# Layer 0 of a two-layer graph network: the sum step two turns behind, the dense chunks three in two turns

### What does this kernel compute?

```python
def layer0(x, src, dst, ew, Wk, bk, Wq, bq, Wv, bv, rel_att, rel_msg):   # 50000 nodes, 25000 edges, dim 128, 8 heads
    k, q, v = ((x @ W.T + b).reshape(N, H, dk) for W, b in ((Wk, bk), (Wq, bq), (Wv, bv)))
    att = ((q[dst] + ew[:, None, None] * rel_att[None]) * k[src]).sum(-1) / sqrt(dk)
    val = jnp.einsum('ehd,hdk->ehk', v[src], rel_msg)
    e = jnp.exp(att - segment_max(att, dst)[dst])
    w = e / segment_sum(e, dst)[dst]
    return relu(segment_sum(w[..., None] * val, dst).reshape(N, D))
...
x = layernorm(x + layer0(x, src, dst, ...))          # edges are sorted by dst
x = layernorm(x + layer1(x, ..., src, dst, edge_type))
```

### Which lines change?

PE and ACT take their part of a sum step at turn i + 2 where DVE took it at turn i (before: i + 1); in the drain it stays i + 1. The dense chunks are planned by a table: up to turn 23 two chunks in even turns and one in odd ones, from turn 25 on one in each odd turn; the last is loaded in turn 43 (before: 45). DVE finishes a chunk's scale at the start of its turn, before queries and scores (before: after them). Small statistics buffers of the dense chunks go from two to four; the chunk's own buffers stay three. The clearing of `delta_table` moves 20 turns back, to turns 20 to 68.

```diff
+XM = 4
+CLEAR_FROM = 20
+def plan_dense():
+    plan, d = {}, LEAD
+    for i in range(NG):
+        n = 2 - i % 2 if i < FIRST_STEP else i % 2
+        if d < NG and n:
+            plan[i] = tuple(range(d, min(d + n, NG)))
+            d += n
+    assert d >= NG
+    return plan
+DENSE_AT = plan_dense()
-LAST_TURN = STEP_TURNS[-1] + 1
+TURNED_AT = [i + (2 if i + 2 < NG else 1) for i in STEP_TURNS]
+TURNED = {i: k for k, i in enumerate(TURNED_AT)}
+LAST_TURN = TURNED_AT[-1]
...
 # SyncE
-                    clear(i)
...
-                if XS + i < NG:
-                    load_x(XS + i)
+                for d in DENSE_AT.get(i, ()):
+                    load_x(d)
+                if 0 <= i - CLEAR_FROM < NG:
+                    clear(i - CLEAR_FROM)
...
 # PE
-                if STEP_AT.get(i - 1) is not None and STEP_AT[i - 1] <= SMALL_STEPS:
-                    sum_step(i, STEP_AT[i - 1])
+                if TURNED.get(i) is not None and TURNED[i] <= SMALL_STEPS:
+                    sum_step(i, TURNED[i])
...
 # ACT
-                k, d = STEP_AT.get(i - 1), i - 1 + LEAD
+                k, spread = TURNED.get(i), DENSE_AT.get(i - 1, ())
-                if spread:
+                for d in spread:
                     x_deviation(d)
...
-                if spread:
+                for d in spread[:1]:
                     x_normalise(d, 0, CH // 2)
                 if turned:
                     copy_sums(k - 2, G)
-                if spread:
+                for d in spread[:1]:
                     x_normalise(d, CH // 2, CH)
+                for d in spread[1:]:
+                    x_normalise(d, 0, CH)
...
 # DVE
             for i in range(LAST_TURN):
+                for d in DENSE_AT.get(i - 1, ()):
+                    x_scales(d)
                 if i < NG:
                     queries(i)
                     scores(i, 0)
                     scores(i, 1)
-                if LEAD <= i - 1 + LEAD < NG:
-                    x_scales(i - 1 + LEAD)
...
-                if i + LEAD < NG:
-                    x_measure(i + LEAD)
+                for d in DENSE_AT.get(i, ()):
+                    x_measure(d)
```

More of the change, by code:

```diff
@@ L535 @@
 STEP_AT = {i: k for k, i in enumerate(STEP_TURNS)}
-LAST_TURN = STEP_TURNS[-1] + 1
+TURNED_AT = [i + (2 if i + 2 < NG else 1) for i in STEP_TURNS]
+TURNED = {i: k for k, i in enumerate(TURNED_AT)}
+LAST_TURN = TURNED_AT[-1]
+assert len(TURNED) == len(STEP_AT)
 assert len(STEP_TURNS) == NG + DRAIN and all(PIECE_ENDS[piece_of(k)] <= i for k, i in enumerate(STEP_TURNS[:NG]))
@@ L545, in ends_before @@
 def ends_before(i, e):
-    return i + sum(STEP_TURNS[g + 2 * (1 - e)] + 1 <= i - 2 for g in range(NG))
+    return i + sum(TURNED_AT[g + 2 * (1 - e)] <= i - 2 for g in range(NG))
 def sums_before(g):
-    return min(STEP_TURNS[g + 2] + 3, NG) + g
+    return min(TURNED_AT[g + 2] + 2, NG) + g
 def hots_before(g):
-    return min(STEP_TURNS[g] + 3, NG) + g
+    return min(TURNED_AT[g] + 2, NG) + g
 def flow0(nc, m):
@@ L582, in flow0 @@
         xin = sb("xin", [P, XS, CH, D])
[L583 to L587, removed]
+        x_st = sb("x_st", [P, XM, CH, 6])
+        x_mv = sb("x_mv", [P, XM, 3, CH])
+        x_sd = sb("x_sd", [P, XM, CH])
+        x_rstd = sb("x_rstd", [P, XM, CH])
+        x_shift = sb("x_shift", [P, XM, CH])
         tops = sb("tops", [P, 2, HEADS, W])
@@ L862, in x_deviation @@
                 act.wait_ge(x_stats, d + 1)
-                nc.scalar.activation(x_sd[0:x_part(d), d % 2, :], x_mv[0:x_part(d), d % 2, 1, :], ACT.Sqrt,
+                nc.scalar.activation(x_sd[0:x_part(d), d % XM, :], x_mv[0:x_part(d), d % XM, 1, :], ACT.Sqrt,
                                      bias=m["eps_col"][0:x_part(d), :], scale=1.0 / D).then_inc(x_sd_ready, 1)
@@ L871, in x_normalise @@
                     last = nc.scalar.activation(xin[0:np, s, j, :], xin[0:np, s, j, :], ACT.Identity,
-                                                bias=x_shift[0:np, d % 2, j:j + 1], scale=x_rstd[0:np, d % 2, j:j + 1])
+                                                bias=x_shift[0:np, d % XM, j:j + 1], scale=x_rstd[0:np, d % XM, j:j + 1])
                 if j1 == CH:
@@ L918, in _ @@
             for i in range(LAST_TURN + 1):
-                k, d = STEP_AT.get(i - 1), i - 1 + LEAD
+                k, spread = TURNED.get(i), DENSE_AT.get(i - 1, ())
                 turned = k is not None and within(k - 2) is not None
-                spread = LEAD <= d < NG
                 if i + 1 < NG:
@@ L971, in x_measure @@
                 dve.wait_ge(x_in[s], 16 * (d // XS + 1))
-                if d >= 2:
-                    dve.wait_ge(x_normed, d - 1)
-                row_stats(nc, link, x_st[:, d % 2, :, :], x_mv[:, d % 2, :, :], np, xin[:, s, :, :], CH)\
+                if d >= XM:
+                    dve.wait_ge(x_normed, d - XM + 1)
+                row_stats(nc, link, x_st[:, d % XM, :, :], x_mv[:, d % XM, :, :], np, xin[:, s, :, :], CH)\
                     .then_inc(x_stats, 1)
             def x_scales(d):
-                e, np = d % 2, x_part(d)
+                e, np = d % XM, x_part(d)
                 dve.wait_ge(x_sd_ready, d + 1)
```

### Where does the old version spend its time?

The page is one execution under the profiler, slowest core; times in us unless marked ns, Lnnn a source line. Parts: engine busy times, 40 slices in busy tenths (PEclk is TensorE's granted clock), DMA queues, the critical chain, the costliest instruction groups (busy, mean ns, idle before and its releaser), DMA issues. The chain is left out here.

```text
span 1835.8 us, 27251 instructions
## 1 busy us (share of the span) xinstructions
PE 1407.4 (77%) x7121; PEld 1027.0 (56%) x7121; DVE 1336.5 (73%) x5582; ACT 850.2 (46%) x2251; POOL 1110.3 (60%) x1198
## 2 busy tenths in 40 slices
PE   1796787688767584660799999999999948788872
PEld 0565565466655474650466666666666636566662
DVE  6456657757577897950678878787888947988883
ACT  1455555455555363540233333333334315777774
POOL 3777777665652777776636666666667525544450
PEclk9989989677777555555799999999999967878885
DMA  3777777766765374540334444444444326878872
GB/s 105 231 231 236 242 232 247 220 206 215 238 193 168 115 227 135 176 155 32 99 93 128 117 126 128 130 130 131 123 129 136 103 93 232 273 256 273 261 252 85
DMA packets 215600, 316.64 MB, mean 172 GB/s; under 512 B 27002, under 2 KB 131782, under 8 KB 215472
## 3 DMA queue, kind: packets, MB, share of 16 engines
q1 hardware_dynamic: 169496, 207.29, 36.5%
q0 software_dynamic: 31488, 56.69, 11.9%
q10 hardware_dynamic: 14488, 51.22, 7.0%
HBM read 168.82 MB, written 154.13 MB: 176 GB/s over the span
## 5 line engine op out<-in xcount | busy, mean ns | idle before, releaser
L656 POOL DMA_INDIRECT gathered_f<-in_x,gather_idx x392 | 374.2, 955 | 193.9 <-issue 110.4
L1384 PE MATMUL ps_p_g<-bases_sb_g,gathered_t_g 128*128 128x512 f32 x784 | 373.8, 597 | 1.4 <-DVE odd_g L1613 0.9
L1613 DVE SCALAR_TENSOR_TENSOR even_g<-ps_p_g,coef,even_g 128x128 f32<-128x128 f32 x588 | 205.6, 350 | 106.1 <-ACT odd_g L1465 105.6
L1297 POOL DMA_INDIRECT delta_table<-rows,scatter_idx x197 | 198.4, 1007 | 121.2 <-DVE rows L1608 67.1
L1312 POOL DMA_INDIRECT gathered_g<-x_table,gather_idx x196 | 188.8, 963 | 118.2 <-PE ps_t_g L1367 60.2
L665 POOL DMA_INDIRECT x_table<-rows,scatter_idx x197 | 200.3, 1017 | 90.3 <-issue 63.4
L1990 POOL TENSOR_TENSOR rows<-rows,a_all_o 128x256 f32<-128x256 f32 x196 | 144.3, 768 | 176.4 <-DMA rows<-delta_table 153.1
L1464 ACT ACTIVATE even_g<-ps_p_g,coef 128x128 f32<-128x128 f32 x196 | 72.2, 368 | 322.0 <-PE ps_p_g L1384 301.0
L871 ACT ACTIVATE xin_f<-xin_f,x_shift_f,x_rstd_f 128x128 f32<-128x128 f32 (+1 forms) x392 | 157.6, 485 | 136.2 <-DVE x_shift_f L981 132.9
L1613 DVE SCALAR_TENSOR_TENSOR odd_g<-ps_p_g,coef,odd_g 128x128 f32<-128x128 f32 x588 | 204.2, 347 | 0.0
L1384 PEld LDWEIGHTS ps_p_g<-bases_sb_g,gathered_t_g 128*128 128x128 f32 x784 | 133.1, 191 | 99.5 <-issue 86.6
(11 more groups left out here) (353 smaller groups left out, 2997.4 us busy)
## 6 DMA issues: line engine op xcount, KB each, us to landing
sums_table<-rows SPq DMA_DIRECT2D x98, 256.0 KB, 3.4
xin_f<-in_x SPq DMA_DIRECT2D x48, 512.0 KB, 4.3
x_table<-xin_f ACTq DMA_DIRECT2D x48, 512.0 KB, 3.7
delta_table<-rows SPq DMA_DIRECT2D x48, 512.0 KB
xg_g<-x_table SPq DMA_DIRECT2D x48, 512.0 KB
rows<-x_table SPq DMA_DIRECT2D x48, 512.0 KB, 5.0
rows<-delta_table SPq DMA_DIRECT2D x48, 512.0 KB, 6.4
out<-rows ACTq DMA_DIRECT2D x48, 512.0 KB, 6.6
```

Source lines behind the costliest of these rows:

```text
L656: nc.gpsimd.indirect_dma_start(out=ends[:, s, e, j, :], out_offset=None, in_=m["x"][:, :], in_offset=bass.IndirectOffsetOnAxis(ap=gather_i ...
L1297: nc.gpsimd.indirect_dma_start(out=m["delta_table"][:, :], out_offset=bass.IndirectOffsetOnAxis(ap=scatter_idx[:, col:col + 1], axis=0), i ...
L1384: mm(ps_p[:, j % 2, half, :, :], ends_t[:, i % 2, j * P:(j + 1) * P], bases_sb[:, half * 512:(half + 1) * 512], start=True, stop=True).the ...
L1613: return stt(out, ps_p[:, j % 2, b // 4, b % 4, :], coef[:, t, b:b + 1], out, ALU.mult, ALU.add)
```

### How fast was the old version?

| | |
|---|---|
| median of three runs (lowest, highest) | 1829.82 us (1823.67, 1831.95) |
| profiled execution, its span | 1837.49 us, 1835.8 us |
| gathers of layer 0 (L656 on POOL) | 392, 374.2 us busy, mean 955 ns, 193.9 us idle before them |
| scatters of layer 0 (L665 on POOL) | 197, 200.3 us busy, mean 1017 ns, 90.3 us idle before them |
| gathers with sum steps (322 to 552 us of the span) | DVE busy 153.7 us, ACT 120.6 us, POOL 140.8 us of 230 us |
| gathers without sum steps (92 to 322 us) | DVE busy 148.3 us, ACT 125.8 us, POOL 174.2 us of 230 us; DMA 0.76 to 0.79 busy |
| last gather issued, first scatter issued (at, in the span) | 570.26 us, 597.81 us |

### What happened to the run time?

The kernel now needs 2.3% less time.

The kernel after took 1784.67 us (median of 4 runs, 1780.96 to 1790.08) against 1830.88 us (4 runs, 1823.67 to 1832.62): a ratio of 0.9769, 95% interval 0.9745 to 0.9792, 46 us off. The two profiled executions, 1837.49 and 1782.81 us, lie 54.7 us apart: the one of before took longer than any of the four runs of its kernel, the one of after a little less than the median of its own.

A forecast was written before the change was run, and what follows sets the result against it. The prediction took layer 0 to be bound by POOL's issue. It summed 37 + 25 - 5 - 4 = 53 us off 1829.8, about 1777 us, range 1753 to 1812.

The forecast's parts named there:

- POOL's issue is the bound: Layer 0: a gather takes 0.955 us of POOL plus 0.30 us of issue, eight making a turn of about 10 us.
- Two turns of distance let DVE finish the step before PE and ACT reach it: Turns with sum steps: most of POOL's 47.1 us wait for PE's transposes goes, 10 us left; minus 37 us.
- the wait of PE for DVE's small products: Sum step: PE, in order, waits for DVE's small_out of the same step (32.1 us), so POOL waits for PE's transposes.
- The last chunk goes two turns earlier: After the last gather: POOL's 26.6 us wait for the last dense chunk's store is removed; minus 25 us.
- I give back 5 us: Drain: scatters start closer behind DVE's steps, with 24.4 us slack at the end and clears beside the loads; 5 us lost.
- I allow 4 us of new stalls: Early turns: three chunks in two turns through three buffers cost 4 us of new stalls.
- The way to slower that I named: Early turns: chunk buffers held up by DVE's weights delay transposes through in-order queues; 1857 us; slower by over 0.5%: 0.09.
- since the scale now comes first: Early turns: ACT's waits for the chunk's scale (62.1 us) shrink; no saving of its own in the sum.
- The bytes stay level, clears making room: Early turns: bytes moved stay level despite more chunks, because the clears make room; no time given.

### Why was the prediction right, and where it was not?

The forecast was 1777 us, faster; measured were 1784.67 us, 46 us less than before, inside the forecast's range of 1753 to 1812. The sum came out near, but one of its causes was wrong and one of its terms far too small. That it came near is in part luck: 11 us too little for the wait for PE and 14 us too little for new stalls nearly cancel.

The main cause: two waits on POOL, whose indirect DMAs bound layer 0, are gone. The wait of the gathers for PE's transposes went from 49.5 to 1.5 us, the wait of the scatters for the store of the last dense chunk from 26.6 us to none. 18.1 us came back as waits for the saves of gathered rows (6.7 to 24.8 us) and 3.2 us in the drain, which gives 53 us; from the first gather of layer 0 to the first of layer 1 the two profiled executions differ by 52 us. Both waits go with the dense plan (the chunks' new places, their scale first, the clears moved), with or without the second turn of distance between DVE and the other two engines (with one turn 5.1 and 0.8 us are left). That POOL's issue is the bound was right: 0.95 us and 0.30 us between two, unchanged.

- **"Two turns of distance let DVE finish the step before PE and ACT reach it", minus 37 us: the cause was wrong, the size too small.** I left 10 us of the wait of POOL for PE; 48 us went. With only PE and ACT moved to two turns behind DVE, chunks as before, 28.8 us of the wait stayed and the kernel took 1810.0 us.

  With the dense plan, but PE and ACT one turn behind as before, 5.1 us stayed and it took 1790.8 us, which is most of the gain. With the scales put back late in that kernel, 2.2 us stayed. So the plan is enough for this wait: there no chunk is measured behind a step on DVE, and ACT has none between the parts of a step. In the kernel before, the copy that PE needs stood on ACT behind half a chunk's normalising, and 5.75 us passed from the step's square root to that copy in one such turn; with the plan and one turn of distance it was 3.0 us. The plan also halves the chunks of the late turns, and whether their places or their number did it was not tested.

  In the kernel after, the second turn of distance puts the chunk on ACT back between the parts of the step; the chunk's scale is ready by then, it is 3.95 us there, and POOL's wait stays away.

  I read the wait of PE for DVE's small products, 32.1 us from 360 to 620 us, as the cause. It was a place where the delay showed, and I read its size wrongly too: 19.3 us of it fall behind the last gather (571 to 620 us). Taking the chunk's work out of the same queues removes 44 us of POOL's wait, the distance alone 21 us. What the distance is worth once the chunks have moved is not settled (1790.8 and 1784.7 us, with overlapping intervals).
- **"The last chunk goes two turns earlier", minus 25 us: right.** The 26.6 us of POOL's wait for the store are gone, and stay gone with the distance taken back (0.8 us); with the distance alone 25.3 us of it stayed.
- **"I give back 5 us" in the drain: right in size.** The scatters wait 3.5 us for ACT's rows there, before 0.3 us. Whether the clears beside the drain are the reason was not tested.
- **"I allow 4 us of new stalls" in the early turns: the term that was mis-sized.** It measured 18 us. The way to slower that I named, three buffers and in-order queues, was there in kind, but it did not go through PE's transposes, nor did DVE or ACT run out of time (DVE was 73% and ACT 66% busy from 100 to 300 us, before 65% and 55%). SyncE issues loads and saves in one order; a load that waited for a free chunk buffer stood in front of the next save (SyncE waited 190.6 us for chunk stores in 210 us, before 125.5 us), and POOL waits for that save before it reuses the buffer. With only SyncE's loads moved behind the next save, the waits for saves were 5.2 us, nothing came in their place, and the kernel took 1769.3 us. The Trainium skill, on the page "Perfetto Trace Analysis", section "DMA Instruction — HWDGE (DVE, Sync)", draws a DMA's semaphore wait on the lane of the sequencer that issues it; this trace agrees, with a save that starts at 232.18 us, right behind a load that had waited and ends at 232.14 us.
- **ACT's waits for the chunk's scale shrink, "since the scale now comes first": right, and worth more than I gave it.** ACT's early wait for the scale (62.1 us) is gone, though part of it moved: ACT waits 27 us longer for the chunk's measured rows, and DVE 24.9 us for ACT's square root. With DVE's finishing of the scale moved to the start of the turn and nothing else, the kernel before took 1797.6 us, with POOL's wait for PE at 21.1 us. I had no term for it in the late turns.
- **"The bytes stay level, clears making room": level they are** (from 100 to 300 us 224 to 247 GB/s before, 211 to 230 after). Whether room was needed is open: with the clears back beside the gathers the kernel took 1792.7 us, and the interval overlaps that of the change.

The parts do not add up: of POOL's 83.1 us of waits (for PE, the saves, the last store and ACT's rows) the second turn of distance alone takes 20.5 us, the earlier scale alone 34.8 and the dense plan with late scales 25.4 in net, 80.7 in all, while together they take 53.3. They cut at the same waits.

### What carries over to other kernels?

When an engine in order serves two streams, look at what stands in its queue in front of the work that the bound engine waits for: here, taking the other stream's work out of the turns with a step (and so half of it out of the late turns) cut the wait for PE from 49.5 to 5.1 us without any greater distance between the engines. A queue that issues DMAs is such a queue too: put a transfer that the bound engine needs (a save that frees its buffer) in front of a prefetch that may have to wait for space. And before two parts of a change are added up in a forecast, ask whether they remove the same wait.

### What did the runs show of the hardware?

The issue of an indirect gather did not feel the other transfers: from 100 to 300 us its mean was 947 ns in the kernel after, with the DMA engines 0.67 to 0.74 busy, and 944 ns with the clears back beside the gathers, where they were 0.80 to 0.83 busy. TensorE's granted clock rose where its stalls went: the stretches from 350 to 400 us before and after (columns: stretch, us; busy us and count of PE, its weight loads, DVE, ACT, POOL; granted clock, DMA share, GB/s):

```profile
350.00:400.00 50.00, 31.50 (x148) 24.02 (x149) 29.52 (x130) 22.90 (x60) 29.10 (x32) 0.69 0.62 191
```

```profile
350.00:400.00 50.00, 38.01 (x234) 27.68 (x235) 38.12 (x161) 25.91 (x64) 37.81 (x41) 1.00 0.70 215
```

Before, with gaps in which PE waited for the step, it had 0.69 of the 2.4 GHz on average, a mix of that level and 1.2 GHz; after, it had 2.4 GHz throughout. A little of POOL's wait hung on it: in a turn of the kernel before, the four transposes that ended a wait of 5.40 us took 1.09 us at 1.2 GHz (392.27 us; granted clock 0.50), where four took 0.63 us at 2.4 GHz in the kernel after (379.07 us). What the clock was worth in all was not measured. In the early turns, where the waits for saves came, it fell: from 100 to 300 us stretches of 50 us had 0.86 to 0.97 before and 0.75 to 0.83 after.
